# A graph attention kernel on one core: small sums on means and variances move from VectorE to GpSimd, and the order of work within a step is new

**Profiler page.** One profiled execution on the slowest core, in us unless ns is written; L12 is line 12 of the kernel. 1 busy time (PEld: TensorE's weight loads), 2 busy tenths in 40 slices (PEclk: granted clock), 3 DMA queues, 4 the chain that ended last, 5 costly groups with the idle time before them and its releaser, 6 DMA issues. The chain is left out here.

```text
span 379.1 us, 6926 instructions
## 1 busy us (share of the span) xinstructions
PE 327.4 (86%) x2244; PEld 302.6 (80%) x2244; DVE 330.5 (87%) x1012; ACT 275.1 (73%) x593; POOL 194.7 (51%) x167
## 2 busy tenths in 40 slices
PE   3095999899898989999898989989898989999790
PEld 1084999889797979889797979879797979998780
DVE  4589959999999999999999999999999999957412
ACT  0468696868878787868878787878878787884342
POOL 3405564654547375554548375554648475645401
PEclk9998799999999999999999999999999999999896
DMA  6861071534434544533443543633443541210102
GB/s 210 237 165 55 12 211 35 134 112 113 128 95 114 165 112 123 156 112 91 135 109 113 167 112 112 165 113 75 148 114 112 168 111 58 57 57 0 57 17 93
DMA packets 33971, 42.41 MB, mean 112 GB/s; under 512 B 1136, under 2 KB 25744, under 8 KB 33936
## 3 DMA queue, kind: packets, MB, share of 16 engines
q0 software_dynamic: 16896, 25.17, 24.6%
q1 hardware_dynamic: 17040, 16.81, 14.2%
HBM read 33.59 MB, written 8.39 MB: 111 GB/s over the span
## 5 line engine op out<-in xcount | busy, mean ns | idle before, releaser
L616 PE MATMUL ps_h<-x_hi,probT_hi 128*128 128x256 f32 x256 | 79.8, 312 | 0.4 <-issue 0.4
L617 PE MATMUL ps_h<-x_lo,probT_hi 128*128 128x256 f32 x256 | 72.8, 284 | 0.0
L618 PE MATMUL ps_h<-x_hi,probT_lo 128*128 128x256 f32 x256 | 72.6, 284 | 0.0
L600 PE MATMUL ps_probT<-ident,prob 128*128 128x128 f32 x256 | 41.6, 289 | 33.4 <-ACT prob L465 30.7
L646 PE MATMUL ps_l<-xn_hi,adj_sb 128*128 128x256 f32 x256 | 66.0, 297 | 2.1 <-POOL xn_lo L249 2.1
L600 PEld LDWEIGHTS ps_probT<-ident,prob 128*128 128x128 f32 x256 | 30.7, 148 | 43.8 <-ACT prob L465 35.2
L249 POOL TENSOR_TENSOR xn_lo<-xn,xn_hi 128x1024 fp32r<-128x1024 f32 x16 | 40.0, 2502 | 49.9 <-ACT xn_hi L499 49.9
L682 PE MATMUL ps_l<-w_sb,xnT 128*128 128x256 f32 x256 | 65.2, 380 | 0.3
L647 PE MATMUL ps_l<-xn_lo,adj_sb 128*128 128x256 f32 x256 | 63.3, 287 | 0.0
L669 PE MATMUL ps_l<-xn,z_sb 128*128 128x256 f32 x256 | 57.9, 379 | 0.0
L485 ACT ACTIVATE exp_h<-ps_h,rden 128x256 f32<-128x256 f32 x64 | 30.3, 474 | 36.9 <-PE ps_h L618 27.6
(11 more groups left out here) (52 smaller groups left out, 691.2 us busy)
## 6 DMA issues: line engine op xcount, KB each, us to landing
adj_sb<-adj POOLq DMA_DIRECT2D x16, 1024.0 KB, 5.9
x_sb<-x SPq DMA_DIRECT2D x16, 512.0 KB, 4.7
x_hi<-x POOLq DMA_DIRECT2D x16, 512.0 KB, 4.1
out<-o_sb SPq DMA_DIRECT2D x16, 512.0 KB, 3.1
attn_cols<-w_attn SPq DMA_DIRECT2D x2, 0.1 KB, 1.6
wfc<-w_fc SPq DMA_DIRECT2D x1, 32.0 KB, 1.7
```

The costliest lines, as they stand in the source:

```text
L600: last = nc.tensor.transpose(ps_probT[c % 2][:, k * P:(k + 1) * P], prob[:, c, k * P:(k + 1) * P], ident[:])
L616: nc.tensor.matmul(ps, probT_hi[:, c, blk], x_hi[n][:, k, :], start=(k == 0), stop=False)
L617: nc.tensor.matmul(ps, probT_hi[:, c, blk], x_lo[n][:, k, :], start=False, stop=False)
L618: last = nc.tensor.matmul(ps, probT_lo[:, c, blk], x_hi[n][:, k, :], start=False, stop=(k == NC - 1))
```

**Starting point.**

| what | value |
|---|---|
| time, median of 3 runs (lowest to highest) | 379.62 us (377.65 to 380.71) |
| the profiled execution: its time, its span | 380.89 us, 379.1 us |
| busy over the span: PE, PEld | 327.4 us (86%), 302.6 us (80%) |
| busy over the span: DVE, ACT, POOL | 330.5 us (87%), 275.1 us (73%), 194.7 us (51%) |
| mean granted TensorE clock | 0.979 of full |
| HBM traffic over the span | 111 GB/s |

**Task.**

```python
x: (16, 512, 256) f32; adj: (16, 512, 512) int32; W_fc: (32, 256); W_attn: (1, 64)

h = einsum('bni,oi->bno', x, W_fc)
f1 = einsum('bno,o->bn', h, W_attn[0, :32])
f2 = einsum('bno,o->bn', h, W_attn[0, 32:])
scores = leaky_relu(f1[:, :, None] + f2[:, None, :], negative_slope=0.2)
scores = where(adj == 0, -1e9, scores)
attn = softmax(scores, axis=2)
x = layernorm(x + elu(einsum('bnm,bmi->bni', attn, x)))      # eps 1e-5

nrm = sqrt(maximum(sum(x * x, axis=-1, keepdims=True), 1e-12))
xn = x / nrm
a = einsum('bts,bsr->btr', einsum('btd,bsd->bts', xn, xn), adj)
x = layernorm(x + einsum('btr,brd->btd', a, x))
```

**Patch.** Four small operations per graph on 128x4 values (variance plus epsilon, variance times 256, variance plus epsilon of the second norm, negated mean of the second norm) are taken out of VectorE's `row_moments` and `row_moments2` and made by GpSimd in two new functions. The lists of calls of GpSimd, VectorE, ScalarE and TensorE are written in a new order, with other graph offsets for some calls. SyncE's list, the buffers and all other functions stay as they are.

```diff
@@ -225,6 +225,16 @@
                 pool.wait_ge(q_ok, g + 1)
                 pool.tensor_tensor(y[n][:], y[n][:], exp_h[:], ALU.add).then_inc(y_ok, 1)
 
+            def shifted_moments(g):
+                if not graph(g):
+                    return
+                n = g % NBUF
+                pool.wait_ge(mv_ok, g + 1)
+                pool.tensor_scalar(moments[n][:, 0, :], mv[n][:, :, 1], LN_EPS, None,
+                                   ALU.add).then_inc(moments_ok, 1)
+                pool.tensor_scalar(moments[n][:, 1, :], mv[n][:, :, 1], float(D), LN_EPS * NORM_EPS, ALU.mult,
+                                   ALU.max).then_inc(moments_ok, 1)
+
             def power(g):
                 if not graph(g):
                     return
@@ -248,6 +258,14 @@
                 pool.wait_ge(xn_hi_ok, g + 1)
                 pool.tensor_tensor(xn_lo[n][:], xn[n][:], xn_hi[n][:].bitcast(F32), ALU.subtract).then_inc(xn_lo_ok, 1)
 
+            def shifted_moments2(g):
+                if not graph(g):
+                    return
+                n = g % NBUF
+                pool.wait_ge(mv2_ok, g + 1)
+                pool.tensor_scalar(ve2[n][:], mv2[n][:, :, 1], LN_EPS, None, ALU.add).then_inc(ve2_ok, 1)
+                pool.tensor_scalar(neg_mean2[n][:], mv2[n][:, :, 0], -1.0, None, ALU.mult).then_inc(ve2_ok, 1)
+
             def power2(g):
                 if not graph(g):
                     return
@@ -263,15 +281,17 @@
                 pool.tensor_tensor(bias2[n][:], scale2[n][:], neg_mean2[n][:], ALU.mult).then_inc(norm2_ok, 1)
 
             for i in STEPS:
-                split_xn(i)
+                power(i - 1)
+                shifted_moments2(i - 3)
+                power2(i - 3)
+                norm(i - 1)
+                shift2(i - 3)
+                split_xn(i - 1)
                 load_x_hi(i + 2)
-                norm(i)
-                load_adj(i + 3)
-                residual_sum(i + 1)
-                split_x(i + 2)
-                power2(i - 1)
-                shift2(i - 1)
-                power(i + 1)
+                residual_sum(i)
+                load_adj(i + 2)
+                split_x(i + 1)
+                shifted_moments(i)
 
         @block.vector
         def _(dve):
@@ -373,11 +393,6 @@
                 for c in range(NC):
                     last = nc.vector.bn_aggr(mv[n][:, c, :], stats[:, c, :])
                 last.then_inc(mv_ok, 1)
-                dve.wait_ge(mv_ok, g + 1)
-                nc.vector.tensor_scalar(moments[n][:, 0, :], mv[n][:, :, 1], LN_EPS, None,
-                                        ALU.add).then_inc(moments_ok, 1)
-                nc.vector.tensor_scalar(moments[n][:, 1, :], mv[n][:, :, 1], float(D), LN_EPS * NORM_EPS, ALU.mult,
-                                        ALU.max).then_inc(moments_ok, 1)
 
             def normalise(g):
                 if not graph(g):
@@ -414,33 +429,30 @@
                 for c in range(NC):
                     last = nc.vector.bn_aggr(mv2[n][:, c, :], stats2[:, c, :])
                 last.then_inc(mv2_ok, 1)
-                dve.wait_ge(mv2_ok, g + 1)
-                nc.vector.tensor_scalar(ve2[n][:], mv2[n][:, :, 1], LN_EPS, None, ALU.add).then_inc(ve2_ok, 1)
-                nc.vector.tensor_scalar(neg_mean2[n][:], mv2[n][:, :, 0], -1.0, None, ALU.mult).then_inc(ve2_ok, 1)
 
             for i in STEPS:
-                residual2(i - 2, 1)
-                masked_f2(i + 1, 2)
-                negate_max(i + 1, 0)
-                residual2(i - 2, 2)
-                residual2(i - 2, 3)
-                masked_f2(i + 1, 3)
                 node_scores(i + 2, 1)
-                residual(i)
-                negate_max(i + 1, 1)
-                row_moments2(i - 2)
-                probT_lo_part(i + 1, 0)
-                row_moments(i)
                 node_scores(i + 2, 0)
-                probT_lo_part(i + 1, 1)
                 denominators(i + 1)
                 normalise(i)
                 probT_lo_part(i + 1, 2)
                 make_mask(i + 2)
                 probT_lo_part(i + 1, 3)
+                residual2(i - 1, 0)
                 masked_f2(i + 2, 0)
-                residual2(i - 1, 0)
+                residual2(i - 1, 1)
                 masked_f2(i + 2, 1)
+                negate_max(i + 2, 0)
+                residual2(i - 1, 2)
+                residual(i + 1)
+                residual2(i - 1, 3)
+                row_moments2(i - 1)
+                masked_f2(i + 2, 2)
+                masked_f2(i + 2, 3)
+                row_moments(i + 1)
+                probT_lo_part(i + 2, 0)
+                probT_lo_part(i + 2, 1)
+                negate_max(i + 2, 1)
 
         @block.scalar
         def _(act):
@@ -537,36 +549,36 @@
                 last.then_inc(o_ok, 1)
 
             for i in STEPS:
+                copy_w(i - 2, 1)
+                probT_hi_part(i, 2)
                 probT_hi_part(i, 3)
+                elu_exp(i, 0)
                 elu_relu(i, 0)
+                elu_exp(i, 1)
                 xn_hi_part(i - 1)
-                elu_exp(i, 1)
                 elu_relu(i, 1)
                 elu_exp(i, 2)
+                lrelu(i + 1, 0)
                 elu_relu(i, 2)
-                lrelu(i + 1, 0)
                 elu_exp(i, 3)
                 elu_relu(i, 3)
+                normalise2(i - 3)
+                scale_z(i - 1, 0)
                 lrelu(i + 1, 1)
-                scale_z(i - 1, 0)
+                scale_z(i - 1, 1)
                 softmax_exp(i + 1, 0)
-                scale_z(i - 1, 1)
+                softmax_exp(i + 1, 1)
                 scale_z(i - 1, 2)
-                lrelu(i + 1, 2)
                 scale_z(i - 1, 3)
                 copy_xnT(i - 1, 0)
-                softmax_exp(i + 1, 1)
+                probT_hi_part(i + 1, 0)
+                probT_hi_part(i + 1, 1)
+                lrelu(i + 1, 2)
+                lrelu(i + 1, 3)
+                copy_w(i - 1, 0)
                 copy_xnT(i - 1, 1)
-                probT_hi_part(i + 1, 0)
-                copy_w(i - 1, 0)
                 softmax_exp(i + 1, 2)
-                lrelu(i + 1, 3)
-                copy_w(i - 1, 1)
-                probT_hi_part(i + 1, 1)
                 softmax_exp(i + 1, 3)
-                probT_hi_part(i + 1, 2)
-                normalise2(i - 2)
-                elu_exp(i + 1, 0)
 
         @block.tensor
         def _(pe):
@@ -684,25 +696,27 @@
                 last.then_inc(o_ps, 1)
 
             for i in STEPS:
-                attend(i, 2)
-                attend(i, 3)
-                make_out(i - 2, 3)
-                for c in range(NC):
-                    make_z(i - 1, c)
                 transpose_prob(i + 1, 0)
-                for d in range(DC):
-                    transpose_xn(i - 1, d)
+                transpose_prob(i + 1, 1)
+                transpose_xn(i - 1, 1)
                 make_w(i - 1, 0)
                 make_w(i - 1, 1)
-                transpose_prob(i + 1, 1)
+                attend(i + 1, 0)
                 transpose_prob(i + 1, 2)
+                transpose_prob(i + 1, 3)
+                attend(i + 1, 1)
                 make_out(i - 1, 0)
-                attend(i + 1, 0)
+                bcast_f2(i + 2)
                 make_out(i - 1, 1)
-                transpose_prob(i + 1, 3)
-                bcast_f2(i + 2)
-                attend(i + 1, 1)
+                attend(i + 1, 2)
+                attend(i + 1, 3)
                 make_out(i - 1, 2)
+                make_out(i - 1, 3)
+                make_z(i, 0)
+                make_z(i, 1)
+                make_z(i, 2)
+                make_z(i, 3)
+                transpose_xn(i, 0)
 
 
 def kernel(x, adj, L0_gnn_W_fc, L0_gnn_W_attn):
```

**Outcome.** The edit saved 6.0% of the run time.

The changed kernel takes 356.38 us (355.6 to 358.12, 4 runs) against 379.59 us; the ratio is 0.940, with a 95% interval of 0.935 to 0.945. Its profiled execution took 356.76 us with a span of 355.0 us.

The account below looks back on a forecast made before the run. With VectorE relieved, TensorE was to bound the step at about 19.4 us, taken as 19.8 with waits. Saving 1.2 us in each of about 15 steps, 18 us, gave 379.6 - 18 = 362 us, range 351 to 376.

Parts of the forecast that it names:

- VectorE sets the pace, and much of its busy time is no work: Steady step of 21.0 us: VectorE busy 20.56 us, partly held in `ve2` (3.08 us on average) while GpSimd streams.
- The change takes it off VectorE: `ve2` and three operations of about 0.17 us leave VectorE, some 3.6 us per step; 20.56 becomes about 17.0.
- TensorE then bounds the step at 19.4 us, and some wait will stay: Steady step after the change: TensorE's unchanged work is the floor, about 19.4 us; with softmax or bank waits, 19.8.
- The size: Whole run: 1.2 us saved in each of about 15 steps, 18 us, with fill and drain unchanged.
- The strongest way to the other side: `normalise` and `make_mask` held 2.4 us each beside GpSimd's splits, softmax delayed: step 21.5 us, 387 us; slower by over 1% 0.11.

**Why the prediction was right in its number and wrong in its reason.**

The prediction was 362 us, between 351 and 376; the kernel went from 379.6 to 356.4 us. That the number came out was luck as far as the reason goes: the move that the prediction reckoned with makes the kernel slower when it stands alone.

**What caused the gain.** The new order of the four lists did it, and not the move of the small sums. With the new order alone, the sums left on VectorE, the kernel took 356.1 us; with the move alone it took 390.8, 3% slower than before. In the new order TensorE never waits in the steady part: the step of one graph went from 21.44 us to the 19.42 us in which TensorE is busy without a break.

**"VectorE sets the pace, and much of its busy time is no work": right, as far as it went.** `ve2`, the 128x4 sum for the second norm, takes 0.17 us by itself. In the kernel before, VectorE sat in it for 3.97 us per step, held until GpSimd's long operations `residual_sum` and `split_x` had ended. Moving one call in VectorE's old list, so that `ve2` ran ahead of them, cut it to 0.17 us and the kernel to 368.6 us. That is less than half of the gain.

**"The change takes it off VectorE": the step that failed.** I took the hold for a property of the operation that showed it, and subtracted its duration. In these runs it belongs to the place: another small operation that VectorE starts there is held instead. With the sums moved and the order kept, `neg_max`, which the softmax needs, was held for 5.38 us in every second step. In one such step TensorE then waited 3.06 us in front of its transposes and ran for some 6 us behind that at the lower of its two clock levels, 1.2 GHz (0.87 granted over the step). The Trainium skill, in "SBUF — State Buffer", section "Who interferes with whom", says that VectorE and GpSimd share a pair of ports that one of them holds for a whole instruction, and that tensor_scalar, or an operation with two inputs in SBUF, can want it on VectorE's side. The trace agrees that both kinds are held: `ve2` (tensor_scalar, one input) for 3.97 us, `neg_max` (two inputs) for 5.38, each until the second of two GpSimd operations ended. In the new order, where the sums stay on VectorE, a hold of 1.00 us remains, and costs nothing, since VectorE has 1.1 us to spare.

**"TensorE then bounds the step at 19.4 us, and some wait will stay": the bound was met, the road to it was not the one described.** I thought that VectorE's freed time would bring TensorE to its floor. With every long hold gone but the old order kept, VectorE had only 17.7 us of work per step, and the step stayed at 20.7 us (370.5 us; 369.5 with the sums on GpSimd). Taking out single waits as well (for the low part of x, for the powers, for the sums behind other work) brought other waits of about the same size and gave 373.6, 372.9 and 376.8 us, with steps of 20.7 to 20.9 us. Putting only TensorE's old sequence into the changed kernel gave 430.7 us. So taking the holds out of the old order is worth 0.8 to 1.0 of the 2.02 us per step, and the rest came only with the new lists. Which calls of which list suffice stays open. That the old lists close into loops over all four engines is how I read one timeline, and is not shown.

**The size.** I reckoned with 1.2 us for 15 steps, 18 us. It was 2.02 us for the eleven steps that had the full 21.44 us, 22.2 us, and 1.9 us from the fill and the drain, which I had left as they were: 24.1 us between the two profiled executions, 23.2 between the medians. The stretch of 21.0 us that I had read was shorter than a step and held 140 of its 142 matmuls. In a whole step before, TensorE was busy for 19.79 us and not 19.36. With the same 142 matmuls it was busy for 19.42 us afterwards, so some 0.4 us of its busy time before was no work. That my floor of 19.4 us agrees with this is luck too: two matmuls too few stood in for it. From the same stretch I had VectorE at 17.0 us and GpSimd at 12.6; they came out at 17.5 and 13.1. None of the 0.4 us of waits that I left to TensorE stayed.

**The strongest way to the other side** was that `normalise` and `make_mask` are held beside GpSimd's long operations in the new order and the time rises to 387 us. They kept their durations (398 and 1,228 ns), but the case did not arise: in the steady steps of the changed kernel `normalise` runs beside small operations of GpSimd and `make_mask` in a pause of it (216.46 to 217.68 us, with `split_xn` from 218.46). With the move alone a hold elsewhere did come about, at `neg_max`, with 390.8 us.

**What to carry to other kernels.**

A long duration of a tiny operation can be a lock that belongs to its place in the queue. Before subtracting it, ask which operation will stand in that place next, and try first to move the call rather than the work. Read a step over a whole period, from one call to the same call of the next graph. And where engines work through fixed lists, relieving one wait may only move it: here moves of single calls left the step at 20.45 us or more, and a new order of all four lists brought it to 19.42.

**What the hardware showed that I had not expected.**

A held operation of VectorE got its turn at the end of the second of two back-to-back GpSimd instructions in the kernel before (178.49 to 182.46 us, where the first ended at 180.12) and with the move alone, but at the end of the first in the kernel with `ve2` moved ahead of `residual` (193.82 to 196.18). What decides this no run shows. With the move alone the hold began 0.68 us before the stream, while GpSimd was issuing the load of adj. With `row_moments` and `power` moved ahead in their lists, `neg_max` took 0.22 us inside such an issue, of the load of x, so an issue alone does not always hold.

GpSimd is held as well where VectorE starts first. `split_xn` takes 2.40 us in the changed kernel, where it starts behind the end of `make_mask`. With the new order alone it started inside `make_mask` (217.66 to 218.87 us), at 218.33, and took 2.80; in the kernel before it took 2.54 (189.90 to 192.44, with `make_mask` until 190.19). In both it ended some 2.25 us after `make_mask`.

Not everything was held beside a stream. In the changed kernel subtractions with one input in PSUM (`probT_lo`) took 0.63 us each beside `split_x`, and the statistics of a norm 0.4 us each beside `residual_sum`, as elsewhere.
